# All units of W but the first loaded packed, in five pieces, the fifth split into the space of tile 0's parts

**Profile.** How to read it: one execution, slowest core, us unless ns; L and a number is a source line. 1 busy time by engine, 2 the same in 40 slices (tenths; PEclk the granted TensorE clock), 3 DMA queues, 4 the chain that set the end, 5 groups by cost and what they waited for, 6 DMA issues and landing times.

```text
span 236.8 us, 3604 instructions
## 1 busy us (share of the span) xinstructions
PE 199.7 (84%) x1162; PEld 148.2 (63%) x1162; DVE 178.8 (75%) x358; ACT 163.8 (69%) x268; POOL 138.7 (59%) x171
## 2 busy tenths in 40 slices
PE   7999979999999999999997979889797979792000
PEld 2676757777768686868684757668585847572000
DVE  3988777989898888888886978788796969785000
ACT  7886896969696969696968594949596785930000
POOL 3068579595959595958585656667675656242000
PEclk9999999999999999999999999999999999999555
DMA  6999999999999999999999999999999999999950
GB/s 226 389 410 401 398 402 387 405 377 411 419 423 425 442 412 442 416 438 409 443 419 442 407 439 417 428 427 426 439 405 440 409 448 417 441 405 445 416 228 22
DMA packets 14562, 94.68 MB, mean 400 GB/s; under 512 B 1616, under 2 KB 2640, under 8 KB 10960
## 3 DMA queue, kind: packets, MB, share of 16 engines
q1 hardware_dynamic: 14256, 93.94, 95.8%
q10 hardware_dynamic: 288, 0.52, 0.7%
HBM read 9.26 MB, written 85.20 MB: 399 GB/s over the span
## 4 chain that ended last, share of the span: by engine, by line
PE 38%; DMA 33%; ACT 8%; DVE 7%; issue 5%; DVEq 0%
DMA out_dram<-out_sb 33%; PE slot L554 15%; PE slot L546 14%; DVE out_sb L457 7%; ACT x_stack L363 4%; PE slot L514 4%; ACT t_sb L371 3%; PE slot L584 3%; PE turned L539 3%; ACT W_stack L350 0%; DVEq L127 0%; DVE t_sb L417 0%; DVEq L456 0%
## 5 line engine op out<-in xcount | busy, mean ns | idle before, releaser
L457 DVE TENSOR_TENSOR out_sb<-slot,x_sb 128x544 f32<-128x544 f32 (+8 forms) x336 | 166.5, 564 | 33.3 <-PE slot L554 21.5
L554 PE MATMUL slot<-W_stack,x_stack 128*128 128x512 f32 (+15 forms) x560 | 137.7, 360 | 0.0
L363 ACT ACTIVATE x_stack<-turned 64x512 fp32r<-64x512 f32 (+1 forms) x220 | 119.6, 544 | 11.7 <-PE turned L539 8.6
L546 PE MATMUL slot<-bias_rows,ones 128*128 128x512 bf16 x336 | 110.8, 383 | 13.2 <-DVE out_sb L457 11.4
L302 POOL TENSOR_TENSOR out_sb<-t_sb,x_sb 128x576 f32<-128x576 f32 (+3 forms) x64 | 81.0, 1286 | 60.1 <-ACT t_sb L371 60.1
L554 PEld LDWEIGHTS slot<-W_stack,x_stack 128*128 128x128 f32 x560 | 95.0, 192 | 13.5 <-issue 0.3
L539 PE MATMUL turned<-ident_r,x_parts 128*128 128x128 f32 (+1 forms) x208 | 72.8, 394 | 0.5 <-ACT x_stack L363 0.5
L546 PEld LDWEIGHTS slot<-bias_rows,ones 128*128 128x128 bf16 x336 | 30.2, 97 | 44.9 <-DVE out_sb L457 17.8
L371 ACT ACTIVATE t_sb<-slot 128x1024 f32<-128x1024 f32 x32 | 32.8, 1026 | 30.9 <-PE slot L554 30.5
L539 PEld LDWEIGHTS turned<-ident_r,x_parts 128*128 128x128 f32 (+1 forms) x208 | 39.8, 195 | 1.2 <-ACT x_stack L363 0.8
L281 POOL TENSOR_TENSOR x_parts<-x_sb,x_parts 128x256 fp32r<-128x256 f32 (+2 forms) x45 | 34.0, 757 | 3.4
(11 more groups left out here) (25 smaller groups left out, 14.8 us busy)
## 6 DMA issues: line engine op xcount, KB each, us to landing
out_dram<-out_sb SPq DMA_DIRECT2D x12, 2816.0 KB, 19.6
out_dram<-out_sb SPq DMA_DIRECT2D x13, 1504.0 KB, 18.9
out_dram<-out_sb SPq DMA_DIRECT2D x13, 880.0 KB, 20.0
x_sb<-in_r_x_dram SPq DMA_DIRECT2D x16, 416.0 KB, 9.7
out_dram<-out_sb SPq DMA_DIRECT2D x3, 1280.0 KB, 8.4
out_dram<-out_sb SPq DMA_DIRECT2D x3, 720.0 KB, 7.6
out_dram<-out_sb SPq DMA_DIRECT2D x3, 576.0 KB, 8.1
out_dram<-out_sb SPq DMA_DIRECT2D x2, 784.0 KB, 8.1
```

The source lines that it names most:

```text
L363: done = nc.scalar.activation(*stack_views(t, h, k), ACT.Copy)
L457: last = nc.vector.tensor_tensor(out_sb[t % 2][:, a:a + w], slot[use_of(t, u) % SLOTS][:, at:at + w], x_sb[t % RING][:, i + 1:F, :].rearra ...
L546: nc.tensor.matmul(slot[use_of(t, u) % SLOTS][:, lo:hi], ones[:, n, :], bias_rows[:, 0:hi - lo], start=True, stop=False)
L554: done = nc.tensor.matmul(slot[use_of(t, u) % SLOTS][:, a:z], x_stack[:, place[i] * P:(place[i] + 1) * P], W_stack[:, unit_at[u] + a:unit_ ...
```

**Starting point.**

- median of three runs: 238.65 us
- the profiled execution: 238.58 us, span 236.8 us
- busy: TensorE, VectorE, ScalarE, GpSimd: 199.7, 178.8, 163.8, 138.7 us
- DMA, moved: 94.68 MB, mean 400 GB/s
- HBM read, written: 9.26 MB, 85.20 MB
- DMA's share of the chain that ended last: 33%

**Task.**

```python
_I, _J = np.triu_indices(26, k=1)              # 325 pairs
v_i, v_j = x[:, i_idx, :], x[:, j_idx, :]      # x: 2048 x 26 x 32, float32
t = jnp.einsum('bpd,ped->bpe', v_i, W) + b[None, :, :]
return t * v_j                                 # 2048 x 325 x 32, float32
```

**Change tried.** Units 1 to 10 now all come packed, in unit order: 9376 columns, padded with 864 columns of zeros to 10240, so five packs of 128x512. The padding and the layout are made on the host. Only unit 0 is still loaded four times over. Since unit 2 is one bank wide, a unit's two banks may now lie in two packs. The fifth pack is split into the two halves of `x_parts[0]`, where the high and low parts of tile 0's x had stood, once all of tile 0 has been turned; `turns(3)` moves ahead of `parts(7)` and `turns(NT + 1)` behind `finish(0, 10)`.

```diff
-SPREAD = (1, 3, 4, 5, 6, 7, 8, 9)
-ORDER = (0, 2, *SPREAD, 10)
+SPREAD = tuple(range(1, len(UNITS)))
...
 def lay_out(w):
...
+    lo = sum(width(i) for i in UNITS[0][0])
+    rest = -(COLS - lo) % (4 * BANK)
+    pieces = np.pad(w[:, lo:], ((0, 0), (0, rest))).reshape(D, (COLS - lo + rest) // (4 * BANK), 4, BANK)
+    return w[:, :lo], pieces.transpose(2, 0, 1, 3).reshape(4 * D, (COLS - lo + rest) // 4)
...
-    USES = [("unit", 0), ("parts", 1), ("parts", 3), ("unit", 1), ("unit", 2), ("parts", 4), ("unit", 3), ("parts", 5), ("unit", 4),
-            ("parts", 6), ("unit", 5), ("parts", 7), ("unit", 6), ("parts", 8), ("unit", 7), ("parts", 9), ("unit", 8), ("unit", 9), ("unit", 10)]
+    USES = [("unit", 0), ("parts", 1), ("parts", 2), ("unit", 1), ("parts", 3), ("unit", 2), ("parts", 4), ("unit", 3), ("parts", 5),
+            ("unit", 4), ("parts", 6), ("unit", 5), ("parts", 7), ("unit", 6), ("parts", 8), ("unit", 7), ("parts", 9), ("unit", 8),
+            ("parts", 10), ("unit", 9), ("unit", 10)]
...
-    W_STEPS = [(0, BANK), (BANK, 2 * BANK)] + [(unit_at[u], unit_at[u] + unit_cols[u]) for u in (2, 10)]
+    W_STEPS = [(0, BANK), (BANK, 2 * BANK)]
...
         def pack(part, j):
 
-            at = unit_at[SPREAD[-1] - (PACKS - 1 - j) % 2] + part * BANK
+            if j == PACKS - 1:
+                return x_parts[0][:, part * 8:(part + 1) * 8, :, :].rearrange("p f r d -> p (f r d)")
+            at = unit_at[8 + j % 2] + part * BANK
             return W_stack[:, at:at + BANK]
...
             load_pack(sp, 1)
-            load_w(sp, 2)
             load_pack(sp, 2)
             load_x(sp, 1)
             load_pack(sp, 3)
-            load_w(sp, 3)
+            load_pack(sp, 4)
...
             def pack_high(j):
-                if j >= 2:
-                    pool.wait_ge(parts_out, 2 * (j - 1))
+
+                if j == PACKS - 1:
+                    pool.wait_ge(x_turned, NT)
+                elif j >= 2:
+                    pool.wait_ge(parts_out, sum(bank_of(u) < 4 * (j - 1) for u in SPREAD))
...
             stack(0, 0)
-            w_high(2)
             stack(0, 1)
             parts(1)
+            parts(2)
             parts(3)
             stack(0, 2)
             stack(0, 3)
...
             parts(9)
+            parts(10)
             stack(1, 0)
             copy(0, 8)
...
             multiply(0, 0)
-            w_low(2)
             multiply(0, 1)
...
             multiply(0, 7)
-
-            dve.wait_ge(parts_out, len(SPREAD))
-            w_both(3)
             multiply(0, 9)
...
             def parts(u):
 
-                k, n = SPREAD.index(u), USES.index(("parts", u))
+                n = USES.index(("parts", u))
                 free(n)
-                j = 2 * k // PARTS
-                pe.wait_ge(pack_high_done, j + 1)
+                banks = range(bank_of(u), bank_of(u) + len(halves(u)))
+                pe.wait_ge(pack_high_done, banks[-1] // PARTS + 1)
...
             parts(1)
-            parts(3)
+            parts(2)
             first(1)
             finish(0, 1)
             turns(1)
+            parts(3)
             first(2)
             finish(0, 2)
             parts(4)
...
+            turns(3)
             parts(7)
             first(6)
             finish(0, 6)
-            turns(3)
             parts(8)
...
             finish(0, 8)
+            parts(10)
             first(9)
-            turns(NT + 1)
             finish(0, 9)
             first(10)
             finish(0, 10)
+            turns(NT + 1)
```

More of the change, by code:

```diff
@@ L32, in unit_pairs @@
 def unit_pairs():
-    return [first_col(i) // D + k for u in ORDER for i in UNITS[u][0] for k in range(F - 1 - i)]
+    return [first_col(i) // D + k for fields, _ in UNITS for i in fields for k in range(F - 1 - i)]
 def lay_out(w):
[L38 to L43, removed]
+    lo = sum(width(i) for i in UNITS[0][0])
+    rest = -(COLS - lo) % (4 * BANK)
+    pieces = np.pad(w[:, lo:], ((0, 0), (0, rest))).reshape(D, (COLS - lo + rest) // (4 * BANK), 4, BANK)
+    return w[:, :lo], pieces.transpose(2, 0, 1, 3).reshape(4 * D, (COLS - lo + rest) // 4)
 def pairwise_bilinear_kernel(nc: bass.Bass, x: bass.AP, W: bass.AP, W_packed: bass.AP, b: bass.AP, out: bass.AP):
@@ L58, in pairwise_bilinear_kernel @@
     unit_cols = [sum(width(i) for i in fields) for fields, _ in UNITS]
-    unit_at = [sum(unit_cols[v] for v in ORDER[:ORDER.index(u)]) for u in range(NU)]
+    unit_at = [sum(unit_cols[:u]) for u in range(NU)]
     assert all(n <= 2 * BANK for n in unit_cols)
@@ L81, in pairwise_bilinear_kernel @@
     piece_of = {i: p for p, (lo, hi) in enumerate(PIECES) for i in range(lo, hi)}
-    W_STEPS = [(0, BANK), (BANK, 2 * BANK)] + [(unit_at[u], unit_at[u] + unit_cols[u]) for u in (2, 10)]
+    W_STEPS = [(0, BANK), (BANK, 2 * BANK)]
     NW = len(W_STEPS)
-    step_of = {0: 1, 2: 2, 10: 3}
-    PACKED = len(SPREAD) * 2 * BANK // 4
+    PACKED = W_packed.shape[1]
     PACKS = PACKED // BANK
@@ L192, in load_w @@
             a, z = W_STEPS[k]
-            n = a if a < RAW_AT else a - len(SPREAD) * 2 * BANK
-            eng.dma_start(W_raw[:, a:z], W[:, n:n + z - a]).then_inc(w_in[k], 16)
+            eng.dma_start(W_raw[:, a:z], W[:, a:z]).then_inc(w_in[k], 16)
         def raw(j):
@@ L199, in pack, with bank_of @@
         def pack(part, j):
-            at = unit_at[SPREAD[-1] - (PACKS - 1 - j) % 2] + part * BANK
+            if j == PACKS - 1:
+                return x_parts[0][:, part * 8:(part + 1) * 8, :, :].rearrange("p f r d -> p (f r d)")
+            at = unit_at[8 + j % 2] + part * BANK
             return W_stack[:, at:at + BANK]
+        def bank_of(u):
+            return (unit_at[u] - RAW_AT) // BANK
         def load_pack(eng, j):
@@ L321, in _ @@
             multiply(0, 8)
+            pool.wait_ge(parts_out, len(SPREAD))
             x_high(2, 0)
@@ L350, in parts @@
                 nc.scalar.activation(W_stack[:, unit_at[u]:unit_at[u] + unit_cols[u]],
-                                     slot[USES.index(("parts", u)) % SLOTS][:, :], ACT.Copy).then_inc(parts_in, 1)
+                                     slot[USES.index(("parts", u)) % SLOTS][:, 0:unit_cols[u]], ACT.Copy).then_inc(parts_in, 1)
             def x_high(p):
@@ L442, in w_low @@
                                         ALU.subtract).then_inc(w_low_done, 1)
[L444 to L448, removed]
             def multiply(t, u):
@@ L571, in free, with halves @@
                     pe.wait_ge(vec_done, vec_units(t, u))
+            def halves(u):
+                return [(lo, min(lo + BANK, unit_cols[u])) for lo in range(0, unit_cols[u], BANK)]
             def parts(u):
-                k, n = SPREAD.index(u), USES.index(("parts", u))
+                n = USES.index(("parts", u))
                 free(n)
-                j = 2 * k // PARTS
-                pe.wait_ge(pack_high_done, j + 1)
+                banks = range(bank_of(u), bank_of(u) + len(halves(u)))
+                pe.wait_ge(pack_high_done, banks[-1] // PARTS + 1)
                 for part in range(2):
                     if part:
[L581 to L586, removed]
+                        pe.wait_ge(pack_low_done, banks[-1] // PARTS + 1)
+                    for h, bank in enumerate(banks):
+                        at = unit_at[10] + bank % PARTS * P + (2 * D, 0)[part]
+                        lo, hi = halves(u)[h]
+                        done = nc.tensor.matmul(slot[n % SLOTS][:, lo:hi], W_stack[:, at:at + P], pack(part, bank // PARTS)[:, 0:hi - lo],
+                                                start=part == 0, stop=part == 1)
                 done.then_inc(parts_out, 1)
-            def halves(u):
-                return [(lo, min(lo + BANK, unit_cols[u])) for lo in range(0, unit_cols[u], BANK)]
             def finish(t, u):
@@ L596, in finish @@
                 elif t == 0:
-                    pe.wait_ge(w_low_done, step_of[u] + 1)
+                    pe.wait_ge(w_low_done, NW)
                 for lo, hi in halves(u):
```

**After the run.** New time over old: 1.0211, so slower.

The changed kernel takes 243.61 us (median of four runs, 243.40 to 244.17) against 238.63 us, a ratio of 1.0211 with a 95% interval of 1.0199 to 1.0223. It is slower by 4.98 us. Its profiled execution took 243.55 us, with a span of 241.8 us.

A forecast was written before the change was run, and what follows sets the result against it. DMA was taken to bound the steady kernel, with the end set by tile 1's first store plus remaining stores. That store's delay came to 4.4 us, of which 3.7 was charged, predicting 242.3 us, range 239.7 to 244.2.

The forecast's parts named there:

- the end is the moment of tile 1's first store plus the remaining stores: Once the load backlog runs out, about 38 to 42 us, remaining stores set the end; first store near 42, not 37.54.
- the 336 KB fewer loads: Loads before tile 1's stores: 0.87 us less at 395 GB/s, a gain only if those stores come as early as before.
- the opposite forecast: Engines absorb the extra work in short waits, tile 1's first store is no later, 0.87 us comes off: 237.8 us; faster 0.10.
- tile 0 comes about 2 us back: In tile 0, six more spreading matmuls and a later parts(3) move stacking from 14.45 to near 16.4: about 2 us back.
- the forecast wait for a slot ahead of unit 4: In tile 0, the copy of parts(4) follows the stacking near 18.8 us, and first(4) waits for its slot.
- parts(10) puts about 2 us more into ScalarE's row: Near tile 0's end ScalarE waits for and copies parts(10), about 2 us; unit 8's copy goes from 27.88 to near 32.
- first(10) waits for unit 8's copy: Near tile 0's end, the slot order makes first(10) wait for ScalarE's copy of unit 8; no separate size given.
- VectorE's saving: VectorE does 2 to 3 us less work, but off the chain that leads to tile 1's first store.
- another half microsecond: At the start of tile 1, turns(NT + 1) follows finish(0, 10), so the stacks behind it slip by another half microsecond.
- three terms: Tile 0 about 2 us back, about 2 us more for parts(10), another half microsecond for turns; taken as 4.4 us.
- That discount: On the delay of tile 1's first store: 3.7 us charged of 4.4, on the ground that the predictor's stalls are counted.

The follow-up runs named there:

- the first four edits: Edits of the changed kernel: unit 8's copy first, 241.02 us; turns ahead of first(10), 242.28; unread 336 KB load, 244.07; parts(3) ahead of finish(0, 1), 243.23.

**Why the prediction was right, and where it was short.**

The main cause: the change makes ScalarE's copy of tile 1's unit 1, and with it tile 1's first store, 5.05 us late (42.59 against 37.54 us), and the rest of the kernel takes the same 199.2 us from that store on, because stores bound it. The kernel became 4.98 us slower. With only the copy of tile 0's unit 8 put ahead of the copy of parts(10) and of the stacking of tile 1, the kernel took 241.02 us: somewhat over half of the loss is the order of ScalarE's work and what waits for it, TensorE's low clock included, and not work. Giving the copy of parts(10) to VectorE as well brought it to 240.33 us. The 1.6 us left lie in the first half of tile 0 for the most part, where the traces show their place but no run took them back.

- That the end is the moment of tile 1's first store plus the remaining stores: right, and the best supported step. Over the kernel before, the changed one and six edits the span less that moment stays within 199.0 to 199.3 us, while the moment itself moves from 37.54 to 43.60 us.
- That the 336 KB fewer loads, put at 0.87 us, are no gain when the stores come late: right. Adding a load of 336 KB that nobody reads, in the kernel that copies unit 8 first, left the time as it was, 240.93 us against 241.02 without it. DMA was idle for half of the stretch from 38 to 42 us even with that load (share 0.51), and in 26 to 30 us its share was 1.03 with the load and 0.81 without. So the opposite forecast named beside it, 237.8 us, asked for something that never happened: the engines did not absorb the work.
- That tile 0 comes about 2 us back by the time of parts(9), since parts(3) leaves TensorE later and the stacking stands behind it: right in size, and in part in its way. The stacking began at 16.37 us against a forecast of 16.4, and the copy of parts(9) was 1.92 us late. Of this TensorE had lost 0.87 us before any wait for ScalarE (its matmuls of parts(5) began at 17.88 us against 17.01); nearly all of the rest came by the forecast wait for a slot ahead of unit 4, 0.86 us. That reordering could take this wait back was not borne out: with parts(3) moved ahead of finish(0, 1) the stacking began at 15.10 us and tile 1's first store came only 0.5 us sooner, since TensorE now waited 0.52 us for a slot that VectorE frees.
- That parts(10) puts about 2 us more into ScalarE's row: right, and somewhat large. It was 1.65 us, a wait of 0.93 and a copy of 0.73. With that copy given to VectorE on top of unit 8's copy first, the kernel took 240.33 us, 0.60 us less than a kernel on the same chip that had it on ScalarE.
- That first(10) waits for unit 8's copy: right, 2.04 us in the trace. What stood behind that wait, a low TensorE clock, the prediction had no term for. VectorE's saving (2.5 us, 178.8 to 176.3 us busy) was off the chain, as said: from 8 to 44 us it waited 13.1 us for TensorE's products, 6.0 us before the change.
- The term that was mis-sized is the last one, "another half microsecond" by which tile 1's stacking slips because TensorE turns the next fields only behind finish(0, 10). It measured 1.48 us. ScalarE waited twice for turned fields, 0.78 and 0.75 us. With the turns put back ahead of first(10) the first wait went and the second stayed, at 0.95 us. The second came from TensorE running slow: after its own 2.04 us wait the granted clock was 0.60 in 34 to 38 us, most of it at 1.2 instead of 2.4 GHz, and a group of two bias matmuls, two turned fields and three products took 2.26 us (34.25 to 36.51), against 1.19 us for such a group at full clock with unit 8's copy first (33.81 to 35.00). In the order that copies unit 8 first, TensorE did not stop there, the clock stayed at 1.00 and both waits were gone.
- The forecast had its three terms come to 4.4 us and charged 3.7. That discount had no row behind it and pointed the wrong way. The terms measured 5.05 us in all, so the forecast of 242.3 us was 1.3 us short of the 243.61 us measured.

**What to carry to other kernels.**

A DMA-bound kernel can still be set by an engine's order of work, once, where the backlog of loads that covered the start ends and the first steady store begins. Find that moment (here the dip of the DMA share at 38 to 42 us), take the chain in front of it, and price a change by what it does to that chain; fewer bytes ahead of it only make DMA idle sooner. When work is added to an engine whose next items feed the next tile, put the item that frees a buffer first: here moving one copy ahead of two others was worth 2.6 us. And when a count by hand of waits comes to a sum, keep the sum.

**What the runs showed of the hardware.**

The granted clock fell in the middle of a kernel whose TensorE is 84% busy. In the changed kernel TensorE was busy for 1.96 of the 4 us from 30 us on, with one wait of 2.04 us in them, and the clock of the next 4 us was 0.60; with 3.45 busy us in that stretch (unit 8's copy first) it stayed at 1.00, and so it did behind 3.15 busy us in 34 to 38 us of the kernel before. With the turns ahead of first(10), TensorE waited 0.40 and 1.00 us, was busy for 2.60 us, and the clock of the next stretch was 0.63. At the low clock a bias matmul of 512 columns took 0.65 us instead of 0.39. How much of this a launch gets varies: in the kernel with the added load, with the same 1.96 busy us in that stretch, the clock was 0.78, 0.50 and 0.87 in three successive stretches, and ScalarE's wait for turned fields grew from 0.78 to 1.92 us. The Trainium skill, "TensorE: Matmul & The Clock Gate", Part 1, describes a gate that passes only four of every eight pulses after the array has idled, 1.2 instead of 2.4 GHz; the trace agrees, with a granted clock of 0.50 in one of these stretches, behind TensorE's wait, and of 1.00 again from 42 us until its last matmuls.

A spread shows in the times too. The three edits with the clock at 1.00 (unit 8's copy first, the same with the load, and parts(10) on VectorE) had runs within 0.5, 0.6 and 0.7 us of each other; the three that kept TensorE's wait ahead of first(10) (the turns ahead of it, the load alone, and parts(3) early) had runs 1.0, 1.1 and 2.1 us apart. The changed kernel had 0.8. In two of these kernels the quicker runs are those with the higher mean granted clock: with the turns ahead of first(10), 241.77 and 241.83 us at 0.959 and 0.963 against 242.73 and 242.79 us at 0.952, and with parts(3) early, 242.01 us at 0.963 against 243.06 to 244.07 us at 0.947 to 0.951. But the kernel before, timed beside the first four edits, was itself 0.9 us apart over seven runs (238.38 to 239.25), at clocks of 0.957 to 0.962 that do not follow the time. So the clock is not all of the spread, and that it makes the rest was not tested.
